# A graph-network layer on one core: the second step's first layer moves to the banks of layer 3, and the loads and splits of the start are rearranged

**Trace summary.** One profiled execution on the slowest core, in us unless ns is written; L12 is line 12 of the kernel. 1 busy time (PEld: TensorE's weight loads), 2 busy tenths in 40 slices (PEclk: granted clock), 3 DMA queues, 4 the chain that ended last, 5 costly groups with the idle time before them and its releaser, 6 DMA issues.

```text
span 1309.1 us, 25878 instructions
## 1 busy us (share of the span) xinstructions
PE 1273.5 (97%) x7662; PEld 1122.4 (86%) x7662; DVE 1162.1 (89%) x2552; ACT 980.3 (75%) x1703; POOL 512.5 (39%) x525
## 2 busy tenths in 40 slices
PE   6999999999999999999999999999999999999992
PEld 5888888888888888888888888888898888888882
DVE  4998888888888999999999999999988888888884
ACT  5878787878788878887888788878866656565652
POOL 0000000000000555655556556555422767666764
PEclk9999999999999999999999999999999999999997
DMA  8567766776664577687786776875634444444521
GB/s 298 168 243 254 282 239 242 247 281 241 242 213 177 169 219 234 203 240 213 208 253 203 218 239 197 240 216 162 199 99 154 120 123 138 132 139 133 143 81 55
DMA packets 94421, 257.12 MB, mean 196 GB/s; under 512 B 17190, under 2 KB 31136, under 8 KB 81996
## 3 DMA queue, kind: packets, MB, share of 16 engines
q1 hardware_dynamic: 63552, 207.69, 45.3%
q0 software_dynamic: 30816, 48.78, 16.8%
HBM read 116.85 MB, written 142.03 MB: 198 GB/s over the span
## 4 chain that ended last, share of the span: by engine, by line
PE 97%; DVE 1%; issue 1%; ACT 1%; POOL 0%; DMA 0%; ACTq 0%; POOLq 0%; DVEq 0%
PE z L933 57%; PE z L974 27%; PE xT L901 10%; PE xT L988 3%; POOL out_dram L566 0%; DMA xin<-in_x_dram 0%; DVE y L866 0%; DVE h_lo L679 0%; ACT h_hi L596 0%; DVE stats L871 0%; ACT x_hi L588 0%; ACT z L598 0%; DVE x_lo L671 0%; DVE mean_var L880 0%; ACT std L626 0%
## 5 line engine op out<-in xcount | busy, mean ns | idle before, releaser
L596 ACT ACTIVATE h_hi<-z,bias 128x512 fp32r<-128x512 f32 (+1 forms) x492 | 339.5, 690 | 198.2 <-PE z L933 191.2
L598 ACT ACTIVATE z<-z,bias 128x512 f32<-128x512 f32 (+1 forms) x492 | 324.3, 659 | 0.0
L679 DVE TENSOR_TENSOR h_lo<-z,h_hi 128x1024 fp32r<-128x1024 f32 (+1 forms) x246 | 296.8, 1207 | 3.6 <-ACT z L598 3.6
L671 DVE TENSOR_TENSOR x_lo<-xT,x_hi 128x1024 fp32r<-128x1024 f32 (+1 forms) x122 | 148.4, 1216 | 72.3 <-ACT x_hi L588 70.6
L524 POOL DMA_INDIRECT aggr_table<-sums,add_at x98 | 167.0, 1704 | 112.0 <-DMA aggr_table<-sums,add_at 70.3
L974 PE MATMUL z<-hi_w,h_hi 128*128 128x256 f32 (+1 forms) x980 | 198.7, 283 | 2.1 <-DVE y L866 2.1
L974 PE MATMUL z<-hi_w,h_lo 128*128 128x256 f32 (+1 forms) x980 | 196.5, 281 | 0.0
L974 PE MATMUL z<-lo_w,h_hi 128*128 128x256 f32 (+1 forms) x980 | 196.5, 282 | 0.0
L651 ACT ACTIVATE y<-y,minus_mean,rstd 128x256 f32<-128x256 f32 (+1 forms) x344 | 182.9, 595 | 1.9 <-DVE minus_mean L815 1.9
L871 DVE BATCH_NORM_STATS2 stats<-y 128x6 f32<-128x256 f32 (+1 forms) x490 | 172.2, 414 | 6.1
L974 PEld LDWEIGHTS z<-hi_w,h_hi 128*128 128x128 f32 (+1 forms) x980 | 159.0, 189 | 12.2 <-issue 2.2
(11 more groups left out here) (87 smaller groups left out, 2056.1 us busy)
## 6 DMA issues: line engine op xcount, KB each, us to landing
aggr_table<-zeros SPq DMA_DIRECT2D x40, 1280.0 KB, 9.8
out_dram<-y SPq DMA_DIRECT2D x48, 1024.0 KB, 4.0
xin<-in_x_dram SPq DMA_DIRECT2D x47, 1024.0 KB
dst_add<-in_dst_dram SPq DMA_DIRECT2D x50, 256.0 KB, 4.3
e_in<-in_edge_attr_dram SPq DMA_DIRECT2D x24, 512.0 KB, 5.1
x_edge<-xg SPq DMA_DIRECT2D x24, 512.0 KB, 5.9
xin<-x_edge SPq DMA_DIRECT2D x24, 512.0 KB, 5.0
xg<-in_x_dram,x_from POOLq DMA_INDIRECT x98
```

What stands on the lines that cost most here:

```text
L596: nc.scalar.activation(hi[:, step.slot(2), m, 0:N], z[:, m, 0:N], ACT.Relu, bias=bias[:, m:m + 1]).then_inc(high_done, 1)
L598: nc.scalar.activation(z[:, m, 0:N], z[:, m, 0:N], ACT.Relu, bias=bias[:, m:m + 1]).then_inc(relu_done, 1)
L671: nc.vector.tensor_tensor(lo[:, :, 0:N], xT[:, :, 0:N], hi[:, :, 0:N].bitcast(FP32), ALU.subtract).then_inc(x_split, 1)
L679: nc.vector.tensor_tensor(lo[:, step.slot(2), :, 0:N], kept[:, :, 0:N], hi[:, step.slot(2), :, 0:N].bitcast(FP32), ALU.subtract).then_inc( ...
```

**Starting point.**

- time, median of 3 runs: 1310.94 us (1308.52 to 1311.26)
- profiled execution: time, span: 1310.86 us, 1309.1 us
- busy share PE, PEld, DVE, ACT, POOL: 97%, 86%, 89%, 75%, 39%
- chain that ended last: PE 97%, DVE 1%, issue 1%, ACT 1%
- ACT ReLU, high part and in place: 690 and 659 ns each
- mean granted TensorE clock: 0.992

**Task.**

```python
aggr = segment_sum(edge_attr_256, dst, 50000)
h = relu(concatenate([x, aggr], -1) @ W1 + b1)     # W1: 512 x 256
h = relu(h @ W2 + b2)
h = h @ W3 + b3
out = layernorm(x + h)                             # over the 256, eps 1e-5
```

**Change tried.** Layer 1 of step 1 writes the banks of `z3`, which layer 3 doesn't use before slot 2. The first x is split in two halves of 128 columns, with a wait for each operand in the first half of layer 1; the transposes of step 1 stand between the halves of layer 1 of step 0. VectorE makes both parts of each weight, of `w3` in slot 1 and of `w1a` in slot 2. The loads of the biases move to ScalarE's queue, the third tile of x ahead of `w3`, `w1a` behind the `dst` loads. The scatter's rows are prepared at the end of slot 1. TensorE transposes the identity 20 times before the first x and 8 times behind it, into `z3`; GpSimd makes the identity first.

```diff
+        def z1_of(step):
+            return z3.rearrange("p (m j) d -> p m (j d)", m=KD) if step.c == 1 else z1
...
@@ sync
             load_weight("w2", w2)
+            load_tile(Step(0, 2))
             load_weight("w3", w3)
-            load_weight("w1a", w1[D:2 * D, :])
-            (loads of bias1, bias2, bias3)
             (loads of dst_i)
-            load_tile(Step(0, 2))
+            load_weight("w1a", w1[D:2 * D, :])
...
@@ scalar
-            high_of_weight("w1x")
-            high_of_x(Step(0, 0))
-            for name in ("w2", "w3", "w1a"):
-                high_of_weight(name)
-            act.wait_ge(biases_loaded, 48)
+            (loads of bias1, bias2, bias3)
+            act.wait_ge(x_transposed, 1)
+            nc.scalar.copy(x_hi[:, 0, :], xT[:, 0, :]).then_inc(first_x_high, 1)
+            nc.scalar.copy(x_hi[:, 1, :], xT[:, 1, :]).then_inc(x_high, 1)
+            act.wait_ge(layer_biases_loaded, 32)
             act.wait_ge(constants, 5)
-            high_of_x(Step(0, 1))
...  relu_of:
-                reached(act, split_done, step.count())
+                own_bank = z is not z1 and z is not z2
+                reached(act, split_done, step.count(plus=-1 if own_bank else 0))
                 for m in range(KD):
...
+                    if z is z1 and step.c == 0 and m == 0:
+                        high_of_x(Step(0, 1))
...  slot:
-                    relu_of(s, z1, bias1, h1_hi, z1_done, h1_relu, h1_high, h1_split)
+                    relu_of(s, z1_of(s), bias1, h1_hi, z1_done, h1_relu, h1_high, h1_split)
...
@@ vector
-            def low_of_weight(n, name):
+            def split_weight(n, name):
+                dve.wait_ge(weights_loaded[name], 16)
+                nc.vector.tensor_copy(w_hi[name][:, :, :], raw[name][:, :, :]).then_inc(weights_high, 1)
                 dve.wait_ge(weights_high, n + 1)
                 nc.vector.tensor_tensor(w_lo[name][:, :, :], raw[name][:, :, :],
                                         w_hi[name][:, :, :].bitcast(FP32), ALU.subtract
...
+            def low_of_first_x(k, high, split):
+                dve.wait_ge(high, 1)
+                nc.vector.tensor_tensor(x_lo[:, k, :], xT[:, k, :], x_hi[:, k, :].bitcast(FP32),
+                                        ALU.subtract).then_inc(split, 1)
+
+            split_weight(0, "w1x")
+            low_of_first_x(0, first_x_high, first_x_split)
+            low_of_first_x(1, x_high, x_split)
+            split_weight(1, "w2")
...  slot:
                 if exists(s + 1):
                     low_of_x(s + 1)
                 if exists(s):
-                    low_of_h(s, z1, h1_hi, h1_lo, h1_relu, h1_high, h1_split)
+                    low_of_h(s, z1_of(s), h1_hi, h1_lo, h1_relu, h1_high, h1_split)
+                if s.c == 0:
+                    dve.wait_ge(bias3_loaded, 16)
+                    add_bias3(dve, nc.vector, s)
+                if s.c == 1:
+                    split_weight(2, "w3")
...
                 if exists(s + 1):
                     add_bias3(dve, nc.vector, s + 1)
+                if s.c == 1:
+                    spare_rows()
                 if 2 <= s.c < 2 + SUB + TAIL_SUB:
                     count_written(s.c - 2)
+                if s.c == 2:
+                    split_weight(3, "w1a")
...
@@ tensor
-            pe.wait_ge(constants, 5)
+            pe.wait_ge(constants, 1)
+            def warm(n):
+                for _ in range(n):
+                    nc.tensor.transpose(z3[:, 0, 0:LANES], identity[:, :], identity[:, :])
...  layer:
-                reached(pe, z_used, step.count())
+                if z is z1 and step.c == 2:
+                    pe.wait_ge(z_used, 1)
+                elif z is z1 or z is z2:
+                    reached(pe, z_used, step.count())
...
+                        if z is z1 and step.c == 0 and m == 0:
+                            first_operand(n)
                         last = nc.tensor.matmul(z[:, m, 0:N], w, v, start=n == 0,
                                                 stop=n == len(passes) - 1)
                     last.then_inc(done, 1)
+                    if z is z1 and step.c == 0 and m == 0:
+                        transpose_x(Step(0, 1))
+            def first_operand(n):
+                operand, count = ((weights_high, 1), (x_high, 1), (weights_split, 1), (weights_split, 1),
+                                  (first_x_split, 1), (x_split, 1))[n]
+                if n == 0:
+                    pe.wait_ge(first_x_high, 1)
+                pe.wait_ge(operand, count)
...
+            warm(20)
             transpose_x(Step(0, 0))
-            transpose_x(Step(0, 1))
+            warm(8)
             def slot(s):
-                if s.c < len(raw):
+                if s.c == 1 or s.c == 2:
                     pe.wait_ge(weights_split, s.c + 1)
+                if s.c == FIRST_EDGE:
+                    pe.wait_ge(weights_split, len(raw))
                 if exists(s):
-                    reached(pe, x_split, s.count(plus=1))
+                    if s.c > 0:
+                        reached(pe, x_split, s.count(plus=1))
...
-                    layer(s, z1, operands, h1_split, z1_done)
+                    layer(s, z1_of(s), operands, h1_split, z1_done)
```

More of the change, by code:

```diff
@@ L242, in bass_gnn_residual_norm @@
         weights_loaded = {n: sem(f"{n}_loaded") for n in raw}
-        biases_loaded = sem("biases_loaded")
+        bias3_loaded = sem("bias3_loaded")
         dst_loaded = sem("dst_loaded")
         weights_high, weights_split = sem("weights_high"), sem("weights_split")
+        layer_biases_loaded = sem("layer_biases_loaded")
         constants = sem("constants")
@@ L255, in bass_gnn_residual_norm @@
         x_transposed, x_high, x_split = sem("x_transposed"), sem("x_high"), sem("x_split")
+        first_x_high, first_x_split = sem("first_x_high"), sem("first_x_split")
         aggr_transposed, aggr_high, aggr_split = (
@@ L466, in _ @@
         def _(pool):
+            nc.gpsimd.memset(identity[:, :], 0.0).then_inc(masks_cleared, 1)
+            pool.wait_ge(masks_cleared, 1)
+            nc.gpsimd.affine_select(out=identity[:, :], in_=identity[:, :], compare_op=ALU.not_equal,
+                                    fill=1.0, base=0, pattern=[[-1, LANES]], channel_multiplier=1
+                                    ).then_inc(constants, 1)
             nc.gpsimd.memset(zeros[:, :], 0.0).then_inc(constants, 1)
@@ L471, in _ @@
                            ).then_inc(constants, 1)
-            nc.gpsimd.memset(identity[:, :], 0.0).then_inc(masks_cleared, 1)
             nc.gpsimd.memset(upto[:, 0, :], 1.0).then_inc(masks_cleared, 1)
@@ L475, in _ @@
             pool.wait_ge(masks_cleared, 3)
-            nc.gpsimd.affine_select(out=identity[:, :], in_=identity[:, :], compare_op=ALU.not_equal,
-                                    fill=1.0, base=0, pattern=[[-1, LANES]], channel_multiplier=1
-                                    ).then_inc(constants, 1)
             nc.gpsimd.affine_select(out=upto[:, 1, :], in_=upto[:, 1, :], compare_op=ALU.is_ge,
@@ L482, in _ @@
                                     ).then_inc(constants, 1)
-            pool.wait_ge(biases_loaded, 48)
             pool.wait_ge(dst_loaded, 32)
@@ L580, in _ @@
         def _(act):
-            def high_of_weight(name):
-                act.wait_ge(weights_loaded[name], 16)
-                nc.scalar.copy(w_hi[name][:, :, :], raw[name][:, :, :]).then_inc(weights_high, 1)
             def high_of_x(step):
@@ L599, in relu_of @@
                                          bias=bias[:, m:m + 1]).then_inc(relu_done, 1)
-            high_of_weight("w1x")
-            high_of_x(Step(0, 0))
-            for name in ("w2", "w3", "w1a"):
-                high_of_weight(name)
-            act.wait_ge(biases_loaded, 48)
+                    if z is z1 and step.c == 0 and m == 0:
+                        high_of_x(Step(0, 1))
+            with nc.allow_non_contiguous_dma(reason="two biases of 256 words, once"):
+                for to, b in ((bias1, b1), (bias2, b2)):
+                    act.dma_start(to[:, :], b.rearrange("(k p) -> p k", p=LANES)).then_inc(
+                        layer_biases_loaded, 16)
+            act.dma_start(bias3[:, :], b3.unsqueeze(0).to_broadcast([LANES, D])).then_inc(
+                bias3_loaded, 16)
+            act.wait_ge(x_transposed, 1)
+            nc.scalar.copy(x_hi[:, 0, :], xT[:, 0, :]).then_inc(first_x_high, 1)
+            nc.scalar.copy(x_hi[:, 1, :], xT[:, 1, :]).then_inc(x_high, 1)
+            act.wait_ge(layer_biases_loaded, 32)
             act.wait_ge(constants, 5)
-            high_of_x(Step(0, 1))
             def slot(s):
                 if exists(s):
-                    relu_of(s, z1, bias1, h1_hi, z1_done, h1_relu, h1_high, h1_split)
+                    relu_of(s, z1_of(s), bias1, h1_hi, z1_done, h1_relu, h1_high, h1_split)
                 if exists(s + 1) and s.c > 0:
@@ L756, in mark_out_row @@
```

(31 more changed lines are left out.)

**After the run.** The edit hardly moved the run time (-0.32%).

The changed kernel takes 1306.63 us, the median of 7 runs (1304.96 to 1307.25), against 1310.82 us for the kernel before beside it (7 runs, 1308.52 to 1311.26): a ratio of 0.9968, 95% interval 0.9959 to 0.9978. The profiled execution took 1307.22 us and its span is 1305.4 us.

What follows compares the result with a forecast made beforehand. TensorE bounds the kernel with 97% of the chain, so only the time before 28.20 us counts: the third step starts at 22.6 us, 5.6 us earlier, taken as 5.2 for the slow clock, giving 1305.7 us, range 1302.5 to 1308.4.

Steps and rivals of the forecast that it cites:

- That only the first 28 us count, and that the shift reaches the end: Whole kernel: the gain is what comes off the first 28.20 us; later work is unchanged, TensorE holding 97% of the chain.
- The times of the start: First two steps: first half of layer 1 ends near 9.7 us; second step's layer 1 runs from 13.6 to 16.4.
- The wait for w3: Before the third step: TensorE waits for w3's split, behind x_lo and h_lo on VectorE: 20.1 + 1.24 + about 1.3 = 22.6 us.
- The slow clock: Behind the pause before the third step: if the slow clock comes back, about 1.5 us of the 5.6 go again.
- The identity transposes: At the start: they should make the first real transposes of x quick, which before took 1.94 us, ending near 7.0.
- The way to slower: Early steps: splits and spare rows (about 4 us), two slow layers (3 us), late first x (2 us): 1314 us; slower 0.05.

**Why the prediction was right, and what it sized wrong.**

**The main cause.** The time fell by 4.2 us because layer 1 of the second step no longer waits for the first step's bank. In the kernel before, TensorE stood 2.68 us until VectorE was done at 18.96 us with `h_lo`, the low part of the first step's ReLU, for which VectorE reads that bank. Then TensorE took 4.37 us, the first 2.6 of them at a granted clock of 0.50, for a layer that took 3.05 us at 1.00 in the third step, and before the third step it stood another 1.07 us for the second step's `h_lo`: 5.1 us in all. With that one edit in the kernel before, both waits and the slow layer were gone and the time was 1305.63 us, against 1310.38 for the kernel before beside it (16 runs); with everything else of the change but not that edit it was 1309.20 us. The start's other edits would win about 2.7 us more on top (1305.63 to 1302.93 us), but only with one wait moved: as the change has it, TensorE waits for the split of w3 before a layer that doesn't use w3, and this costs 3.7 us by the medians (1306.63 against 1302.93 us with the wait ahead of layer 3).

**That only the first 28 us count, and that the shift reaches the end.** Right. TensorE has no gap that matters behind the third step, and the lead of 3.93 us when its layer 1 ends is still 3.62 us at TensorE's last layers. The two profiled executions differ by 3.64 us (1310.86 and 1307.22), the medians by 4.2 us.

**The times of the start.** The prediction let the second step's layer 1 start near 13.6 us and end at 16.4; the trace has 13.96 and 17.02 us. The step that failed was what binds: the first half of layer 1 was to end near 9.7 us, a term made of x and its halves alone, and ended at 10.26. w1x landed only at 7.31 us, and VectorE then did four things in a row, 0.44 + 0.69 us for both parts of w1x and 1.21 us for the two halves of `x_lo`. The change itself made w1x late: in the five kernels with the new order of loads it took 5.9 to 6.1 us to land, with the loads of before 5.3 us in both kernels; which of the moved loads does this wasn't tested.

**The wait for w3.** Named, and the time of the third step's start came out closely, in part by luck: TensorE was forecast to be through with layer 2 at 20.1 us and to start the third step at 22.6 us; it was through at about 20.7 and started at 22.71. The half microsecond of delay from the start was made up in two terms: VectorE's `h_lo` before the split began at 20.38 us, while TensorE was still at layer 2, and not behind it as in the sum, and the split was put at about 1.3 us and took 1.1 us in the chain. VectorE's copy of 128x512 from fp32 to fp32r takes 0.43 us and the subtraction 0.69 us. The Trainium skill, VectorE: DVE Perf Modes, section Mode 2×_2P — use both read ports for one tensor, says that a copy in SBUF can use both read ports for one tensor and an operation on two tensors can't; the trace agrees that the copy is quicker, by a factor of 1.6.

**The slow clock.** This was the mis-sized term. The prediction said that it could cost about 1.5 us behind that pause, and counted only 0.4 us of it, a figure between none and all that it doesn't derive: 5.6 us less 0.4 gave 5.2 us and 1305.7 us. In the profiled execution it cost 1.56 us in full (4.61 against 3.05 us), and the granted clock was 0.50 between 23.5 and 26.9 us. With the pause filled with 16 transposes of the identity the granted clock stayed at 1.00, the layer took 3.06 us and the time was 1304.97 us, 1.7 us less by the medians, although the third step started only 0.15 us sooner. 5.49 - 1.56 = 3.93 us is the lead that the trace shows. The Trainium skill, TensorE: Matmul & The Clock Gate, section What's actually happening, says that "the default state is throttled, and activity releases the throttle"; the trace agrees in part: 0.50 behind the pause and 1.00 again from 26.9 us, with matmuls all the while, but with the bank left out the same pause left it at 1.00.

**The identity transposes.** Right in direction: the first transposes of x took 1.30 us instead of 1.94. Leaving out all 28 cost 1.6 us (1304.54 against 1302.93 us, both with the wait for w3 moved; on another chip, and 1.3 us by the ratios to the kernel before), because the first half of layer 1 then took 2.99 us and the second transposes 1.72 us on the chain. That these were slow by the clock is argued from the durations: the record of the granted clock shows 1.00 there.

**The way to slower.** The prediction's way to a longer time was that the splits and the scatter's rows on VectorE hold up each early step, that two layers run slowly, and that the bias loads delay the first x. A part of it came about: the split of w3 held TensorE up for 2.04 us, and one layer ran slowly, by 1.56 us. The first x was there at 5.87 us as before, and the split of w1a and the scatter's rows held up nothing that TensorE waited for.

**What to carry to other kernels.**

Put a wait beside the first instruction that reads the data: a wait two layers too early cost 3.7 us here, nearly as much as the whole change won. When several parts go in together, try the one that frees a buffer alone: here its few lines reached about the same time (1305.63 against 1306.63 us). Where TensorE must pause, work on a free bank is worth a try: with the pause ahead of the third step filled the clock stayed at 1.00 in the one profile taken, and the median fell by 1.7 us, though three of seven runs were as short without it. Such work before the first x was worth 1.3 to 1.6 us, with the clock as its cause argued and not shown.

**What was not expected.**

A pause of the same length doesn't always cost the clock. Behind 2.04 us of waiting the granted clock fell to 0.50 in the profiled execution of the kernel with the whole change, and stayed at 1.00 in that of the one without the bank. This need not be a difference of the two kernels. The 7 times of the changed kernel lie in two groups, 1304.96 to 1305.21 us (three) and 1306.63 to 1307.25 us (four, with the profiled one), about 1.7 us apart; the 10 times without the bank lie in 1306.63 to 1307.89 us (four, with the profiled one) and 1309.11 to 1309.48 us (six); and with the pause filled the 5 times lie between 1304.86 and 1305.87 us. That fits a fall of the clock in some executions of one kernel and not in others, and then the wait for w3 alone costs 2.1 us (1305.07, the middle one of the quicker three, against 1302.93 us) and the clock the rest of the 3.7. It was shown in one profile of each kernel only, and why it falls in one and not in another stays open.
